# A gathered expert layer on one core: tiles laid out by head and by token of a quarter, heads summed by 32-column products

### What does this kernel compute?

```python
q = hidden_states @ Wq.T
...
sim = jnp.einsum('pbthn,hkpn->pbthk', q, keys)
sx, ix = jax.lax.top_k(sim[0], TOPK)
sy, iy = jax.lax.top_k(sim[1], TOPK)
all_scores = (sx[..., :, None] + sy[..., None, :]).reshape(b, t, HEADS, TOPK * TOPK)
all_indices = (ix[..., :, None] * NUM_KEYS + iy[..., None, :]).reshape(b, t, HEADS, TOPK * TOPK)
scores, pk = jax.lax.top_k(all_scores, TOPK)
indices = jnp.take_along_axis(all_indices, pk, axis=-1)
down = down_embed[indices]
up = up_embed[indices]
w = jnp.einsum('btd,bthkd->bthk', hidden_states, down)
w = jax.nn.silu(w) * jax.nn.softmax(scores, axis=-1)
experts_states = jnp.einsum('bthk,bthkd->btd', w, up)
mlp = jax.nn.silu(hidden_states @ Wg.T) * (hidden_states @ Wu.T) @ Wd.T
return mlp + experts_states
```

### What does the change do?

The selection is laid out anew. A gathered tile's 128 tokens are four quarters of 32, and a partition now stands for (head, token of a quarter), with the quarter along the free dimension, where before a partition was a token and the head lay along the free dimension. `sims` makes this layout itself: 32 products of 32 stationary columns and 256 streamed columns, each into a strip of 32 PSUM partitions, in place of 4 products of 128 columns with 512. The selection on VectorE runs as before in size. A fetch brings, for one quarter and one expert rank, the rows of all heads of 32 tokens, so there are as many indirect DMAs as before, of the same size. The dot products need h in that layout: SyncE issues 16 DMAs for each tile (32 partitions of 257 words) from `h` to `h_quarters`. ScalarE writes 128x32 matrices (`merges`) in place of 128x128 diagonals, and `experts` sums the four heads with products of 32 columns, one for each quarter, into four strips of PSUM partitions; the extra product with the last row becomes four. The dense tiles keep their layout. Two weights of the attention block are put into a buffer that is used later, and two small buffers are merged, to make room.

```diff
+    QUARTERS_LANDED = 16 * 16
     QUAD = 32
+    QUARTERS = P // QUAD
     HALF_T = QUAD // 2
-    assert GROUPS == 8 and SLOTS == QUAD and XS == QUAD
+    assert GROUPS == TOPK and SLOTS == QUAD and XS == QUAD and QUARTERS == HEADS == GS
...
-        attn_sb = sb("attn_sb", [P, 4, P])
+        attn_sb = sb("attn_sb", [P, 2, P])
...
-        h = sb("h", [P, 2, D])
+        h = sb("h", [P, D + 1])
+        h_quarters = sb("h_quarters", [P, 2, QUARTERS, D + 1])
         h_d = sb("h_d", [P, D])
         ht_g = sb("ht_g", [P, 2, KT, P])
         ht_d = sb("ht_d", [P, 2, KT, P])
         idx = sb("idx", [P, 2, SLOTS], I32)
-        pv = sb("pv", [P, 2, SLOTS + 1])
-        dots = sb("dots", [P, 2, SLOTS + 1])
-        silu = sb("silu", [P, 2, SLOTS + 1])
-        w = sb("w", [P, 2, SLOTS + 1])
+        pv = sb("pv", [P, 2, QUARTERS + SLOTS])
+        dots = sb("dots", [P, 2, SLOTS])
+        silu = sb("silu", [P, 2, QUARTERS + SLOTS])
+        w = sb("w", [P, 2, QUARTERS + SLOTS])
...
-        onehot = sb("onehot", [P, NH2 * TOPK, TOPK], BF16)
-        picked = sb("picked", [P, NH2 * TOPK, TOPK], BF16)
+        onehot = pair_sum[:, :, :, :].rearrange("p h a b -> p (h a b)").bitcast(BF16).rearrange("p (f a) -> p f a", a=TOPK)
...
-        diag = sb("diag", [P, DIAGS, GS, P])
-        diag_last = sb("diag_last", [P, P])
+        ident_quad = sb("ident_quad", [P, QUAD])
+        merge = sb("merge", [P, DIAGS, GS, QUAD])
+        merge_last = sb("merge_last", [P, QUARTERS, QUAD])
...
+            def load_quarters(n):
+
+                sp.wait_ge(h_ready, n.i + 1)
+                sp.wait_ge(last_dotted, n.i + 1)
+                need(sp, dots_ready, GROUPS * (n.i - 1))
+                for q in range(QUARTERS):
+                    for hd in range(HEADS):
+                        sp.dma_start(h_quarters[QUAD * hd:QUAD * (hd + 1), n.i % 2, q, :],
+                                     h[QUAD * q:QUAD * (q + 1), :]).then_inc(quarters_landed[n.i % 2], 16)
...
+                    if seg == 1 and win + 1 < windows:
+                        load_quarters(G[win + 1])
...
-                            bass.IndirectOffsetOnAxis(ap=idx[:, c.i % 2, GS * g + j:GS * g + j + 1], axis=0),
+                            bass.IndirectOffsetOnAxis(ap=idx[:, c.i % 2, TOPK * j + g:TOPK * j + g + 1], axis=0),
...
-                    dve.tensor_scalar(h[:, n.i % 2, :], x1_of(n), mean, rstd, ALU.subtract,
+                    if n.i > 0:
+                        dve.wait_ge(quarters_landed[(n.i - 1) % 2], QUARTERS_LANDED * ((n.i - 1) // 2 + 1))
+                        dve.wait_ge(a_ready, a_fill["turn", False, n.i - 1] + 1)
+                    dve.tensor_scalar(h[:, 0:D], x1_of(n), mean, rstd, ALU.subtract,
                                       ALU.mult).then_inc(h_ready, 1)
                     dve.wait_ge(h_ready, n.i + 1)
-
-                    ffn_chain.did(dve.tensor_tensor_reduce(products[:, 0, :], h[:, n.i % 2, :], last_sb[:, 0:D], 1.0, 0.0, ALU.mult,
-                                                           ALU.add, dots[:, n.i % 2, 0:1]))
-
-            def sim(ph):
-                return ps_sim[ph // HEADS][:, NKEYS * (ph % HEADS):NKEYS * (ph % HEADS + 1)]
+                    dve.tensor_tensor_reduce(products[:, 0, :], h[:, 0:D], last_sb[:, 0:D], 1.0, 0.0, ALU.mult,
+                                             ALU.add, h[:, D:D + 1]).then_inc(last_dotted, 1)
+
+            def sim(n, ph):
+
+                if n.dense:
+                    return ps_sim[ph // HEADS][:, NKEYS * (ph % HEADS):NKEYS * (ph % HEADS + 1)]
+                place = 2 * (ph % QUARTERS) + ph // QUARTERS
+                return ps_sim[place // 4][:, NKEYS * (place % 4):NKEYS * (place % 4 + 1)]
...
-                ffn_chain.did(dve.scalar_tensor_tensor(out=pv[:, n.i % 2, 1:SLOTS + 1], in0=idx[:, n.i % 2, :],
-                                                   scalar=float(LAST), in1=prob[:, :], op0=ALU.is_lt, op1=ALU.mult))
+                ffn_chain.did(dve.scalar_tensor_tensor(
+                    out=pv[:, n.i % 2, QUARTERS:QUARTERS + SLOTS].rearrange("p (k q) -> p q k", q=QUARTERS),
+                    in0=idx[:, n.i % 2, :].rearrange("p (q k) -> p q k", k=TOPK), scalar=float(LAST),
+                    in1=prob[:, :].rearrange("p (q k) -> p q k", k=TOPK), op0=ALU.is_lt, op1=ALU.mult))
                 ffn_chain.settle()
-                ffn_chain.did(dve.tensor_reduce(pv[:, n.i % 2, 0:1], clamped[:, :], AX_X, ALU.add))
-                ffn_chain.settle()
+                ffn_chain.did(dve.tensor_reduce(pv[:, n.i % 2, 0:QUARTERS],
+                                                clamped[:, :].rearrange("p (q k) -> p q k", k=TOPK), AX_X, ALU.add))
+                weighted[n] = ffn_chain.n
...
-                        dve.wait_ge(ffn_steps, ffn_chain.n)
+                        dve.wait_ge(last_dotted, min(c.i + 2, gathered_tiles))
+                        dve.wait_ge(quarters_landed[c.i % 2], QUARTERS_LANDED * (c.i // 2 + 1))
                     dve.wait_ge(gathered[n % RING], 16 * GS * (n // RING + 1))
-                made = dve.tensor_tensor_reduce(products[:, s % GS, :], h[:, c.i % 2, :], rows[:, GS * (n % RING) + s % GS, 0:D],
-                                                1.0, 0.0, ALU.mult, ALU.add, dots[:, c.i % 2, 1 + s:2 + s])
+                made = dve.tensor_tensor_reduce(products[:, s % GS, :], h_quarters[:, c.i % 2, s % GS, 0:D],
+                                                rows[:, GS * (n % RING) + s % GS, 0:D], 1.0, 0.0, ALU.mult, ALU.add,
+                                                dots[:, c.i % 2, s:s + 1])
                 if s % GS == GS - 1:
                     made.then_inc(dots_ready, 1)
 
             def weigh(n):
 
                 c, g = G[n // GROUPS], n % GROUPS
-                a, b = (0 if g == 0 else 1 + GS * g), 1 + GS * (g + 1)
-                dve.wait_ge(silu_ready, n + 1)
+                a, b = (0 if g == 0 else QUARTERS + GS * g), QUARTERS + GS * (g + 1)
+                dve.wait_ge(silu_ready, n + 1 + c.i + 1)
+                if g == 0:
+                    dve.wait_ge(ffn_steps, weighted[c])
...
+            dve.tensor_reduce(ident_quad[:, :], ident.rearrange("p (b t) -> p t b", t=QUAD), AX_X,
+                              ALU.add).then_inc(ident_quad_ready, 1)
...
-                act.activation(silu[:, c.i % 2, a:b], dots[:, c.i % 2, a:b], ACT.Silu).then_inc(silu_ready, 1)
-
-            def diags(n):
+                act.activation(silu[:, c.i % 2, QUARTERS + GS * g:QUARTERS + GS * (g + 1)],
+                               dots[:, c.i % 2, GS * g:GS * (g + 1)], ACT.Silu).then_inc(silu_ready, 1)
+
+            def merges(n):
                 c, g = G[n // GROUPS], n % GROUPS
                 act.wait_ge(w_ready, n + 1)
 
                 need(act, rows_used, n + 1 - DIAGS)
-                for j in range(0 if g == 0 else 1, GS + 1):
-                    made = act.activation(diag[:, n % DIAGS, j - 1, :] if j else diag_last[:, :], ident, ACT.Copy,
-                                          scale=w[:, c.i % 2, GS * g + j:GS * g + j + 1])
-                made.then_inc(diag_ready, 1)
+                if g == 0:
+                    act.wait_ge(ident_quad_ready, 1)
+                    for q in range(QUARTERS):
+                        act.activation(merge_last[:, q, :], ident_quad[:, :], ACT.Copy, scale=w[:, c.i % 2, q:q + 1])
+                for q in range(GS):
+                    col = QUARTERS + GS * g + q
+                    made = act.activation(merge[:, n % DIAGS, q, :], ident_quad[:, :], ACT.Copy,
+                                          scale=w[:, c.i % 2, col:col + 1])
+                made.then_inc(merge_ready, 1)
...
-                of = h_d[:, :] if n.dense else h[:, n.i % 2, :]
+                of = h_d[:, :] if n.dense else h[:, 0:D]
...
-                    for kt in range(KT):
-                        made = pe.matmul(ps_sim[f][:, :], ht_of(n)[:, kt, :], wk_sb[:, kt, 512 * f:512 * (f + 1)],
-                                         start=(kt == 0), stop=(kt == KT - 1))
+                    if n.dense:
+                        for kt in range(KT):
+                            made = pe.matmul(ps_sim[f][:, :], ht_of(n)[:, kt, :], wk_sb[:, kt, 512 * f:512 * (f + 1)],
+                                             start=(kt == 0), stop=(kt == KT - 1))
+                    else:
+                        for q in (2 * f, 2 * f + 1):
+                            for kt in range(KT):
+                                keys_of = wk_sb[:, kt, :].rearrange("p (f h k) -> p h f k", f=2, k=NKEYS)
+                                for hd in range(HEADS):
+                                    to = ps_sim[f][QUAD * hd:QUAD * (hd + 1), 2 * NKEYS * (q % 2):2 * NKEYS * (q % 2 + 1)]
+                                    made = pe.matmul(to.rearrange("p (f k) -> p f k", k=NKEYS),
+                                                     ht_of(n)[:, kt, QUAD * q:QUAD * (q + 1)], keys_of[:, hd, :, :],
```

(56 more changed lines are left out.)

### What did one profiled run look like?

One profiled execution on the slowest core, in us unless ns is written; L12 is line 12 of the kernel. 1 busy time (PEld: TensorE's weight loads), 2 busy tenths in 40 slices (PEclk: granted clock), 3 DMA queues, 4 the chain that ended last, 5 costly groups with the idle time before them and its releaser, 6 DMA issues. The chain is left out here.

```text
span 1319.4 us, 22839 instructions
## 1 busy us (share of the span) xinstructions
PE 1146.1 (87%) x6360; PEld 971.2 (74%) x6360; DVE 992.5 (75%) x5131; ACT 563.5 (43%) x1505; POOL 919.9 (70%) x876
## 2 busy tenths in 40 slices
PE   5487878899888889988888998889889997988998
PEld 4275577788767778877678887768878776877887
DVE  5877886778788867877877876897787688777653
ACT  1253344544334464433545443444643434454343
POOL 3677566677766776776677677667767766676774
PEclk9699899999999999999999999999999999999999
DMA  4333222133322122432222232322223232112232
GB/s 163 103 98 92 65 76 61 52 96 94 115 55 59 51 61 72 115 95 68 59 56 53 74 108 78 88 66 52 60 69 110 76 88 64 44 44 55 81 96 68
DMA packets 109727, 101.52 MB, mean 77 GB/s; under 512 B 47596, under 2 KB 84588, under 8 KB 109152
## 3 DMA queue, kind: packets, MB, share of 16 engines
q0 software_dynamic: 69120, 57.72, 17.3%
q1 hardware_dynamic: 40048, 42.21, 10.1%
q10 hardware_dynamic: 432, 0.14, 0.0%
HBM read 264.64 MB, written 4.19 MB: 204 GB/s over the span
## 5 line engine op out<-in xcount | busy, mean ns | idle before, releaser
L454 POOL DMA_INDIRECT rows<-in_table,idx x864 | 907.1, 1050 | 387.1 <-issue 264.4
L1069 PE MATMUL ps_g<-rows,diag 128*128 128x256 f32 x1728 | 427.4, 392 | 54.2 <-ACT diag L886 54.2
L886 ACT ACTIVATE diag<-consts_sb,w 128x128 f32<-128x128 f32 x864 | 275.4, 389 | 405.0 <-DVE w L713 404.9
L1069 PEld LDWEIGHTS ps_g<-rows,diag 128*128 128x128 f32 x1728 | 327.9, 196 | 123.8 <-ACT diag L886 69.2
L703 DVE CUSTOM_DVE_ANT_0 products<-h,rows 128x256 f32<-128x256 f32 x864 | 347.2, 418 | 23.1 <-DMA rows<-in_table,idx 17.4
L1033 PE MATMUL ps_sim<-wk_sb,ht_g 128*128 128x512 f32 x216 | 106.1, 637 | 22.4 <-ACT ht_g L867 11.2
L1045 PE MATMUL ps_u<-ht_g,wu_sb 128*128 128x128 f32 x864 | 110.7, 283 | 14.5 <-DVE mlp_m L721 14.5
L1045 PEld LDWEIGHTS ps_u<-ht_g,wu_sb 128*128 128x128 f32 x864 | 105.2, 199 | 15.5 <-DVE mlp_m L721 15.5
L1045 PE MATMUL ps_a<-ht_g,wg_sb 128*128 128x128 f32 x864 | 106.4, 276 | 0.0
L1045 PEld LDWEIGHTS ps_a<-ht_g,wg_sb 128*128 128x128 f32 x864 | 103.8, 192 | 2.0
L1055 PE MATMUL ps_g<-wd_sb,mlp_m 128*128 128x256 f32 x432 | 102.9, 381 | 0.0
(11 more groups left out here) (139 smaller groups left out, 1386.0 us busy)
## 6 DMA issues: line engine op xcount, KB each, us to landing
up_sb<-in_table SPq DMA_DIRECT2D x48, 512.0 KB
rows<-in_table,idx POOLq DMA_INDIRECT x864
x_sb<-in_x SPq DMA_DIRECT2D x32, 128.0 KB, 2.3
ctx_sb<-in_ctx SPq DMA_DIRECT2D x32, 128.0 KB, 2.9
out_y<-o_sb SPq DMA_DIRECT2D x32, 128.0 KB
wg_sb<-in_wg_t SPq DMA_DIRECT2D x1, 1024.0 KB, 8.7
wu_sb<-in_wu_t SPq DMA_DIRECT2D x1, 1024.0 KB, 10.6
wd_sb<-in_wd_t SPq DMA_DIRECT2D x1, 1024.0 KB, 12.6
```

Of the source, the lines that this page charges most:

```text
L454: pool.indirect_dma_start(rows[:, GS * (n % RING) + j, :], None, table, bass.IndirectOffsetOnAxis(ap=idx[:, c.i % 2, GS * g + j:GS * g + j ...
L886: made = act.activation(diag[:, n % DIAGS, j - 1, :] if j else diag_last[:, :], ident, ACT.Copy, scale=w[:, c.i % 2, GS * g + j:GS * g + j ...
L1069: made = pe.matmul(ps_g[:, 0:D], diag[:, n % DIAGS, j - 1, :] if j else diag_last[:, :], up, start=(s == 0), stop=(s == SLOTS))
```

### How fast was the old version?

| what | value |
| --- | --- |
| median of 3 runs | 1320.61 us (1315.15 to 1321.42) |
| the profiled execution's own time | 1321.23 us |
| its span | 1319.4 us |
| mean granted TensorE clock | 0.972 of full speed |
| TensorE matmul busy (PE) | 1146.1 us, 87% |
| TensorE weight load busy (PEld) | 971.2 us, 74% |
| VectorE busy (DVE) | 992.5 us, 75% |
| GpSimd busy (POOL) | 919.9 us, 70% |
| ScalarE busy (ACT) | 563.5 us, 43% |

### What was expected?

GpSimd's fetches (907.1 us) and own gaps (264.4 us) share the limit with TensorE's expert products, floor 1214 us. The wait on the products falling by a third gave 1320.6 - 35 = about 1285 us, range 1232 to 1370.

### Did it help?

Change in run time: -4.9%.

| what | before | after |
| --- | --- | --- |
| median time | 1321.01 us (1315.15 to 1321.8, 4 runs) | 1254.77 us (1252.44 to 1256.15, 4 runs) |
| ratio to before | | 0.9506, 95% interval 0.9475 to 0.9537 |
| span of the profiled execution | 1319.4 us | 1254.4 us |
| mean granted TensorE clock | 0.972 | 0.907 |
| PE / PEld busy | 1146.1 / 971.2 us | 988.4 / 742.1 us |

The account below looks back on a forecast made before the run.

Parts of the forecast that it names:

- the ring's places: Buffer places for GpSimd's fetched rows, freed by TensorE's expert products; 105.1 us of GpSimd's idle time ends with those products.
- The price of the strips: On TensorE, 32-column strips overlapping only by half: 1.1 us for a group, 7 us for the selection's 64 entries.
- full overlap of the strips: On TensorE, four strips wholly side by side: about 0.45 us a group, about 275 us given back, 1235 us in all.
- the 25 us that TensorE was expected to gain: TensorE's net gain at half overlap: 136 us from expert products, less 92 us for selection and 17 us for last row.
- The step that failed: On TensorE, a float32 product's second entry waits in its strip; a group gives back 0.63 us, 136 us in all.
- the 92 us for the key scores: TensorE's selection products in strips: 7 us instead of 3.67, costing 27 x 3.4 = 92 us.
- the 17 us for the last row's products: On TensorE, the last row's extra product becomes four products, claimed to cost 17 us.
- The floor that the prediction took: Span without the 105.1 us of GpSimd idle time ending with the expert products: 1319.4 - 105.1 = 1214 us.
- The chain through ScalarE: From weight to product: 32-column matrices shorten it by perhaps 0.5 us of ScalarE's 1.28 us for four.
- The copies of h: Copies of h into the new layout, needed a window later, so they should be hidden; no size given.
- The other side: On TensorE, strips one after another: groups stay 1.73 us, selection takes 13.8 us; about 1540 us; slower 0.26.

### Why was the forecast right in direction and too small in size?

The prediction said faster, 1285 us with a range of 1232 to 1370, and the kernel took 1254.8 us. The direction held, and so did the path: TensorE gives the ring's places back earlier, and GpSimd waits less for them. The price of the strips did not hold, and the gain of 66 us was nearly twice the 35 us forecast. That the time still lies inside the range is owed to its lower end, which was drawn for full overlap of the strips, the case held less likely; the 35 us themselves, a third of GpSimd's wait, were not worked out from the 25 us that TensorE was expected to gain.

**The main cause.** TensorE's expert products were what GpSimd waited for most, after its own pace. The change replaced four products of 128 columns for each group by four of 32 columns in four strips of PSUM partitions, which run side by side: 1.73 us for a group became 0.57 us, and GpSimd's idle time that ends with these products fell from 105.1 to 35.5 us, while the span fell by 65.0 us. With only these products made 128 columns wide again, and everything else of the change kept, the kernel took 1312.8 us and GpSimd's wait for them was 102.6 us; in the old layout, with three of the four products of a group left out, it took 1252.7 us. So cheaper expert products are enough by themselves, and without them 58 of the 66 us are gone.

**The step that failed: how far strips overlap.** The prediction took only half of the work in strips to overlap, because the second of a float32 product's two entries would wait for the first in its strip and hold up the next strip: 1.1 us for a group, 7 us for the key scores. The trace shows 0.57 us and 3.66 us. The key scores decide it: 64 entries at 0.22 us (1.73 us for 8) in four strips make 3.5 us if all four are always busy, and the trace has four entries begun before 0.21 us have passed, then the next four. No second entry holds up the next strip. At the full clock the expert products thus gave back 1.16 us x 216 = 250 us, not 136. The costs set against it were not there either: not the 92 us for the key scores, which were busy for 106.1 us in all before and 110.0 us after, and not the 17 us for the last row's products, 0.43 us from start to start after and 0.51 us before in the stretches shown. The Trainium skill, page "TensorEngine Tiling (Array Packing)", section "Key Properties", says that tiles operate independently and can execute weight loads and products in parallel; the 3.66 us agree, for float32 products.

**From TensorE's gain to the time.** For full overlap the prediction named 1235 us, with most of the wait gone. Two thirds of it went (69.6 of 105.1 us), and 1254.8 us was measured. GpSimd's own fetches and the gaps between them that no engine ends fill 906.0 + 269.7 = 1175.7 us of the span of 1254.4 us, and only 35.5 + 20.4 = 55.9 us of waits for other engines are left between them. Three runs of the changed kernel show both limits: with a quarter of the fetches left out it took 1228.8 us, with dot products on VectorE over 32 of 256 features 1205.0 us, with both 1150.1 us. GpSimd and VectorE each stand right behind the limit that was lifted, so that some 280 us less of expert products on TensorE (427.4 to 146.7 us busy) came out as 66 us. The floor that the prediction took, 1214 us, was not one either: it left the fetches at their length (1050 ns) and 17.7 us of waits for indices in. With short dot products on VectorE the fetches took 1024 ns, 3.4 us of those waits were left, and the kernel ran in 1205 us.

**The chain through ScalarE.** The prediction counted on perhaps 0.5 us less for a group from the smaller matrices; the mean of one went from 389 to 309 ns, 0.32 us for four. Putting 0.50 us for each group, 108.6 us of ScalarE's time, in front of them cost 15 us in all, about a seventh. A seventh of the 54 us that the smaller matrices took out is some 7 us, an estimate, and not the main effect.

**The copies of h.** They were expected to be hidden a window ahead, and nearly are: VectorE waited for them once, 5.2 us in all, in the trace after. They add to SyncE's queue (its share of the DMA engines went from 10.1% to 14.5%), and with all of them kept and only the products 128 columns wide again, the kernel was still 0.5% faster than before.

**The other side did not happen.** Strips one after another would have made the key scores 13.8 us long, and they take 3.66 us. The 1540 us that the prediction gave for that case is not its sum: 10 us in each of 27 windows on top of 1320.6 us would make about 1591 us if all of it showed.

### What carries over to other kernels?

When a matrix product only picks or sums within blocks of 32 outputs, make it 32 columns wide and put the blocks into four different strips of PSUM partitions, one right after the other: here four such float32 products cost about a third of four full ones. Price what an engine gives back by the waits that end with it, not by its busy time, and look at once for the engines that stand right behind: here 280 us of relieved work were worth 66 us, and leaving out a quarter of the fetches and shortening the dot products gave 26 and 50 us alone but 105 us together. An engine's floor read from its own rows holds only while its neighbours' load stays the same.

### What did the runs show of the hardware beyond that?

TensorE's clock fell as its load fell. The mean granted clock was 0.972 before and 0.907 after; it was 0.959 with the products 128 columns wide in the new layout and 0.907 with one product of four in the old one, so that it goes with the relief of TensorE and not with the strips. In the trace after, two stretches of the same kind of product show both levels, 1.2 and 2.4 GHz. First the busy time in windows (the PE column first, granted clock after the POOL column), then the timeline of TensorE:

```profile
1064.00:1068.00 4.00, 3.29 (x15) 3.29 (x16) 3.83 (x16) 0.32 (x3) 3.26 (x3) 0.50 0.20 54
1075.00:1077.00 2.00, 2.00 (x20) 2.00 (x19) 1.86 (x12) 0.60 (x1) 1.62 (x2) 1.00 0.22 59
```

```profile
1064.71 3.79 PE L1103 MATMUL ps_u<-ht_g,wu_sb 128*128 128x128 f32 x16 [4.59 <-DVE mlp_m L759]
...
1075.46 1.95 PE L1103 MATMUL ps_u<-ht_g,wu_sb 128*128 128x128 f32 x16
```

After 4.59 us of idling 16 entries took 3.79 us at a granted clock of 0.50, the level of 1.2 GHz; without a gap 16 of the same kind took 1.95 us at 1.00, that of 2.4 GHz. The lower clock gave back a part of the gain on TensorE in groups that the change did not touch, for example (columns as in part 5; the first two lines are of before, the others of after):

```profile
L1045 PE MATMUL ps_a<-ht_g,wg_sb 128*128 128x128 f32 x864 | 106.4, 276 | 0.0
L1107 PE MATMUL ps_d<-up_sb,weight_t 128*128 128x256 f32 x320 | 74.6, 381 | 0.0
L1103 PE MATMUL ps_a<-ht_g,wg_sb 128*128 128x128 f32 x864 | 128.6, 311 | 0.0
L1166 PE MATMUL ps_d<-up_sb,weight_t 128*128 128x256 f32 x320 | 89.3, 434 | 0.0
```

The same two groups took 107.2 and 76.5 us with the wide products in the new layout, at 0.959, and 121.9 and 88.5 us with one product of four in the old layout, at 0.907. Whether the time would fall further if the clock were held up was not tried.

The fetches on GpSimd were a little shorter with short dot products on VectorE: 1024 ns on average in place of 1049 ns, 21 us over 864 fetches, and with a quarter of the fetches left out 1031 ns in place of 1053 ns. The reason is open.
